# A mean per FFN matrix, its own place for the third ternary matrix, and w_o split by ScalarE and DVE in unit 0's value products

## The edit

The three means are taken one at a time, each from its own PSUM bank as soon as its |w| sum is there, and clip and round become steps of their own in the plan. The third ternary matrix is written to a place that no earlier one holds. w_o goes to the place of the token weights, is asked for once these have been transposed, and is split in four parts of two pairs in gaps 9 to 12, high half on ACT, low half on DVE; POOL has no part in it any more. The last two value-weight parts and the means get other banks, and the waits follow.

```diff
 PREP_PLAN = {
     0: [("part", 4), ("part", 5)],
     1: [("part", 6), ("part", 7), ("abs", 0)],
-    2: [("embed", 1), ("abs", 1)],
-    3: [("abs", 2), ("rows", 1), ("rows", 2), ("rows", 3)],
-    4: [("mean", 0), ("clip", 0), ("quant", 0), ("part", 8), ("part", 9)],
-    5: [("part", 10), ("part", 11), ("clip", 1), ("quant", 1)],
-    6: [("turn", 0)],
-    7: [("turn", 1), ("clip", 2), ("turn", 2)],
-    8: [("quant", 2), ("turn", 3)],
-    9: [("turn", 4)],
-    10: [("turn", 5)],
+    2: [("abs", 1), ("embed", 1), ("mean", 0), ("clip", 0)],
+    3: [("abs", 2), ("rows", 1), ("rows", 2), ("round", 0), ("rows", 3), ("mean", 1)],
+    4: [("quant", 0), ("clip", 1), ("round", 1), ("part", 8), ("part", 9), ("mean", 2)],
+    5: [("quant", 1), ("clip", 2), ("round", 2), ("part", 10), ("part", 11)],
+    6: [("quant", 2), ("turn", 0)],
+    7: [("turn", 1)],
+    8: [("turn", 2)],
+    9: [("turn", 3), ("wo", 0)],
+    10: [("turn", 4), ("wo", 1)],
+    11: [("turn", 5), ("wo", 2)],
+    12: [("wo", 3)],
 }
+WO_PARTS = 4
 PARTS = [(m, c, g) for m, g in ((0, 0), (1, 0), (0, 1), (1, 1), (2, 0), (2, 1)) for c in range(C2)]
...
             return buffer.rearrange("p a b -> p (a b)")[:, 0:8 * DIM].rearrange("p (r c) -> p r c", c=DIM)
         wq_nat = natural(q_nat[:, :, :])
-        wo_nat = ffn_nat[:, 2, :].rearrange("p (r c) -> p r c", c=DIM)
+        wo_nat = kept.tok_nat[:, :, :]
+        def wo_part(of, k):
+            return of[:, k * (PAIRS // WO_PARTS):(k + 1) * (PAIRS // WO_PARTS), :]
         qkv_nat = [wq_nat, natural(k_nat[:, :, :]), natural(pt_img_all[:, :, :])]
         x_rows = kept.late[0:XROWS, 0:3072].rearrange("r (g k) -> r g k", g=GROUPS)
         x_perm = kept.late[0:XROWS, 3072:6144].rearrange("r (g w k) -> r g w k", g=GROUPS, w=GRID)
...
         h_t = p_img[:, :, :, :].rearrange("q p e k -> q (p e k)")[:, 0:C2 * LATER * N_IMG].rearrange("q (e r) -> q e r", e=C2)
         TOK_BANKS = [bank_ad[:, 0, :], bank_ad[:, 1, :], s_ps[:, 0, :]]
         X_BANKS = [s_ps[:, 1, :], pt_ps[:, 0, :], pt_ps[:, 1, :], y_ps[:, 0, :], y_ps[:, 1, :], bank_ad[:, 0, :]]
-        PART_BANKS = [pt_ps[:, 0, :], pt_ps[:, 1, :], y_ps[:, 1, :], bank_ad[:, 0, :]] + [y_ps[:, 1, :], y_ps[:, 0, :]] * 4
+        PART_BANKS = [pt_ps[:, 0, :], pt_ps[:, 1, :], y_ps[:, 1, :], bank_ad[:, 0, :]] + [y_ps[:, 1, :], y_ps[:, 0, :]] * 3 + [s_ps[:, 1, :], y_ps[:, 1, :]]
         COLUMN_BANKS = [y_ps[:, 0, :], s_ps[:, 0, :]]
         ROW_BANKS = [bank_ad[:, 1, :], s_ps[:, 1, :], s_ps[:, 0, :], s_ps[:, 1, :]]
...
         bias_ready, stats_ready, mv_ready, eps_added, rstd_ready = names(
             "bias_ready stats_ready mv_ready eps_added rstd_ready")
         scratch = [kept.wgu_t[:, 0, :], kept.wgu_t[:, 1, :], kept.wd_t[:, :, :].rearrange("p j e -> p (j e)")]
-        ternary = [ffn_b, kept.late[:, 1024:2048].bitcast(BF16), ffn_b]
+        ternary = [ffn_b, kept.late[:, 0:1024].bitcast(BF16), kept.late[:, 1024:2048].bitcast(BF16)]
+        MEAN_BANKS = [y_ps[:, 1, :], y_ps[:, 0, :], s_ps[:, 0, :]]
         def prepared(n):
...
                     sp.dma_start(h_all[:, TILES + 1 + t:UNITS * TILES:TILES, :],
                                  data.txt.rearrange("(u s) p d -> s p u d", s=UNIT)[t, :, 1:UNITS, :]).then_inc(later_in, 16)
-                sp.wait_ge(quant_ready, 3)
+                sp.wait_ge(tok_full, 3)
                 sp.dma_start(wo_nat, data.w_o.rearrange("(r p) c -> p r c", p=P)).then_inc(wo_in, 16)
                 for n in range(UNITS + 1):
                     if n > 0:
...
                                 dst[:, j % NQ, :, :], probs[:, j % NP, :, cols],
                                 row_inv[:, j % NP, :].unsqueeze(2).to_broadcast([P, 2, cols.stop - cols.start]),
                                 ALU.mult).then_inc(ready, 1)
-                        if not last and j % 2 and j > 1:
-                            low_wo(j // 2 - 1)
                     if not last:
-                        low_wo(PAIRS - 1)
                         pool.wait_ge(eps_added, 2)
                         nc.gpsimd.tensor_tensor(ln_rstd[:, TILES:], ln_rstd[:, TILES:], half_power[:, TILES:],
                                                 ALU.pow).then_inc(rstd_ready, 1)
...
                         elif kind == "quant":
                             act.wait_ge(quant_rounded, k + 1)
-                            if k == 1:
-                                act.wait_ge(quant_ready, 1)
-                            if k == 2:
-                                act.wait_ge(prep_full, 2)
+                            act.wait_ge(quant_ready, k)
                             nc.scalar.activation(ternary[k], ffn_nat[:, k, :], ACT.Identity, bias=magic_neg[:, :]).then_inc(quant_ready, 1)
+                        elif kind == "wo":
+                            act.wait_ge(wo_in, 16)
+                            nc.scalar.activation(wo_part(kept.wo_hi, k), wo_part(wo_nat, k), ACT.Copy).then_inc(wo_hi_ready, 1)
                         elif kind == "turn" and k % 2:
                             act.wait_ge(prep_full, k + 1)
                             nc.scalar.activation(prepared(k), PREP_BANKS[k].bitcast(BF16), ACT.Copy).then_inc(prep_act, 1)
...
                             if i > 1:
                                 exps(2 * i)
                             exps(2 * i + 1)
-                        if not last and i <= PAIRS:
-                            act.wait_ge(wo_in, 16)
-                            nc.scalar.activation(kept.wo_hi[:, i - 1, :], wo_nat[:, i - 1, :], ACT.Copy).then_inc(wo_hi_ready, 1)
                     if not unit:
                         for step in LAST_PLAN:
...
                     m, c, g = PARTS[k]
                     pe.wait_ge(qkv_in[m], 16)
                     if k >= 4:
-                        pe.wait_ge(part_freed, k - 1)
+                        pe.wait_ge(part_freed, k - 1 if k < 10 else 9)
+                    if k in (8, 9):
+                        pe.wait_ge(prep_dve, k - 7)
+                    if k == 10:
+                        pe.wait_ge(rows_added, UNITS)
                     if k == 5:
                         pe.wait_ge(column_moved, 1)
                     for r in range(4):
...
                     if of.n == 0 and t == 1:
-                        pe.wait_ge(wo_parted, chunks.stop)
+                        pe.wait_ge(wo_parted, chunks.stop * WO_PARTS // PAIRS)
                     pe.wait_ge(y_lo_ready, of.after(TURNS, (0 if t == 1 else PAIRS // 2) + (chunks.stop + 1) // 2))
                     for p in chunks:
                         for lh, rh in ((0, 0), (1, 0), (0, 1)):
...
                             rows(k)
                         elif kind == "mean":
-                            pe.wait_ge(rows_added, 3)
-                            pe.wait_ge(abs_ready, 3)
+                            if k < 2:
+                                pe.wait_ge(part_freed, 7 + k)
+                            else:
+                                pe.wait_ge(rows_added, 3)
+                            pe.wait_ge(abs_ready, k + 1)
                             pe.wait_ge(ones_ready, 1)
-                            nc.tensor.matmul(s_ps[:, 0, 0:3], ones[:, :], abs_sum[:, :], start=True, stop=True).then_inc(mean_full, 1)
+                            nc.tensor.matmul(MEAN_BANKS[k][:, 0:1], ones[:, :], abs_sum[:, k:k + 1], start=True, stop=True).then_inc(mean_full, 1)
                         elif kind == "turn":
                             pe.wait_ge(quant_ready, k // 2 + 1)
-                            if k < 2:
-                                pe.wait_ge(rows_added, 3 + k)
                             if k == 0:
-                                pe.wait_ge(prep_dve, 1)
-                            if k == 2:
-                                pe.wait_ge(part_freed, len(PARTS))
-                            if k in (3, 4):
-                                pe.wait_ge(prep_dve, 1 if k == 3 else 3)
-                            elif k == 5:
+                                pe.wait_ge(prep_dve, 3)
+                            elif k < 4:
+                                pe.wait_ge(part_freed, (11, 10, 12)[k - 1])
+                            elif k == 4:
+                                pe.wait_ge(prep_dve, 5)
+                            else:
                                 pe.wait_ge(prep_act, 2)
                             bank = PREP_BANKS[k].bitcast(BF16).rearrange("p (r q) -> p r q", q=P)
                             for r in range(8):
...
                                 dve.wait_ge(prep_full, k + 1)
                                 nc.vector.tensor_copy(prepared(k), PREP_BANKS[k].bitcast(BF16)).then_inc(prep_dve, 1)
                             return
+                        if kind == "wo":
+                            dve.wait_ge(wo_hi_ready, k + 1)
+                            nc.vector.tensor_tensor(wo_part(kept.wo_lo, k), wo_part(wo_nat, k), wo_part(kept.wo_hi, k).bitcast(F32),
```

(23 more changed lines are left out.)

## The program it belongs to

```python
BATCH, N_IMG, N_TXT, DIM, HEADS, DH, INNER = 8, 36, 128, 256, 16, 64, 1024
h = patches(x) @ W.T + b + pos                       # 36 image tokens of each sample
h = concatenate([h, txt], axis=1)                    # 164 tokens
q, k, v = (einsum('ntc,hdc->nhtd', layernorm(h), w) for w in (w_q, w_k, w_v))
a = softmax(causal(q @ k.T / sqrt(DH)), axis=3)
h = h + (a @ v).reshape(n, t, -1) @ w_o
def weight_quant(w):
    scale = 1.0 / clip(mean(abs(w)), EPS)            # one mean over the whole matrix
    return clip(round(w * scale), -1, 1) / scale
def bitlinear(x, w): return act_quant(x) @ weight_quant(w).T
x = layernorm(h)
g, u = bitlinear(x, w_gate), bitlinear(x, w_up)
h = h + bitlinear(square(relu(g)) * u, w_down)
```

## Baseline

| | |
|---|---|
| median of 3 runs | 342.69 us (341.08 to 344.19) |
| profiled execution | 340.96 us, its span 339.2 us |
| PE busy | 306.7 us (90%) |
| DVE, ACT, POOL busy | 240.4, 172.0, 93.9 us |
| chain that ended last | PE 79%, DVE 8%, ACT 6%, DMA 3%, issue 2% |
| PE clock, 40 slices | 9999959799999999999999999999999999999896 |
| third "quant" on ACT | starts 58.82 us, takes 2.00 us |
| one pair of w_o, high half on ACT | 0.41 us at 74.16 us, eight of them |
| one pair of w_o, low half on POOL | 0.72 us |
| |w| and its sum on ACT, per matrix | 1.91 us and 0.20 us |
| clip, round on DVE, per matrix | 1.28 us, 1.23 us |

### Profiler output for the unedited kernel

One profiled execution on the slowest core, in us unless ns is written; L12 is line 12 of the kernel. 1 busy time (PEld: TensorE's weight loads), 2 busy tenths in 40 slices (PEclk: granted clock), 3 DMA queues, 4 the chain that ended last, 5 costly groups with the idle time before them and its releaser, 6 DMA issues.

```text
span 339.2 us, 7723 instructions
## 1 busy us (share of the span) xinstructions
PE 306.7 (90%) x2840; PEld 250.0 (74%) x2840; DVE 240.4 (71%) x724; ACT 172.0 (51%) x482; POOL 93.9 (28%) x194
## 2 busy tenths in 40 slices
PE   0799778899999999999999999999999999999464
PEld 0679776667799877778898767788988677888132
DVE  1373666269968878589587776896788767966992
ACT  1537645767621565666315657572146665640461
POOL 6010000067652011556220115553100064640121
PEclk9999959799999999999999999999999999999896
DMA  8994000500000000100000002000000020000001
GB/s 223 330 354 175 1 2 2 159 0 2 3 3 0 2 1 22 47 10 2 2 2 1 1 4 66 11 3 2 2 0 2 2 66 11 3 3 0 0 1 42
DMA packets 14565, 13.22 MB, mean 39 GB/s; under 512 B 5248, under 2 KB 13872, under 8 KB 14528
## 3 DMA queue, kind: packets, MB, share of 16 engines
q1 hardware_dynamic: 13816, 11.54, 11.2%
q10 hardware_dynamic: 712, 1.20, 1.2%
HBM read 10.21 MB, written 1.34 MB: 34 GB/s over the span
## 4 chain that ended last, share of the span: by engine, by line
PE 79%; DVE 8%; ACT 6%; DMA 3%; issue 2%; POOL 1%; SPq 0%; POOLq 0%; DVEq 0%
PE bank_ad L845 16%; PE pt_ps L845 12%; PE y_ps L1134 6%; PE pt_ps L867 5%; PE pt_ps L1107 5%; PE s_ps L900 4%; PE s_ps L867 4%; PE y_ps L1137 4%; PE s_ps L1079 3%; PE bank_ad L1079 3%; PE y_ps L923 3%; DMA late<-in_x 3%; ACT late L718 2%; PE pt_ps L1112 2%; PE y_ps L912 1%
## 5 line engine op out<-in xcount | busy, mean ns | idle before, releaser
L546 POOL TENSOR_TENSOR p_txt_n<-late,row_inv 128x256 f32<-128x256 f32 x64 | 39.2, 613 | 41.9 <-DVE row_inv L1458 41.9
L718 ACT ACTIVATE late<-s_ps,neg_max 128x164 f32<-128x164 f32 x64 | 24.8, 393 | 26.9 <-DVE neg_max L1452 21.4
L1468 DVE COPY late<-pt_ps 128x256 f32<-128x256 f32 x64 | 26.5, 415 | 8.5 <-PE pt_ps L1112 8.3
L1134 PE MATMUL y_ps<-pt_img,v_bd 72*64 72x164 f32 x256 | 30.3, 315 | 0.0
L718 ACT ACTIVATE late<-bank_ad,neg_max 128x164 f32<-128x164 f32 x64 | 24.8, 396 | 6.0 <-DVE neg_max L1452 6.0
L517 POOL TENSOR_TENSOR amax<-amax,w_coef 128x1 f32<-128x1 f32 (+1 forms) x12 | 2.3, 189 | 89.5 <-DVE late L1330 89.5
L1137 PE MATMUL y_ps<-late,v_txt 128*64 128x128 f32 x256 | 24.9, 272 | 0.0
L727 ACT ACTIVATE y_hi<-y_ps 128x328 fp32r<-128x328 f32 x32 | 14.3, 446 | 20.6 <-PE y_ps L1137 20.3
L1452 DVE TENSOR_REDUCE neg_max<-s_ps 128x2 f32<-128x328 f32 x32 | 15.8, 493 | 11.9 <-PE s_ps L1088 11.6
L1107 PE MATMUL pt_ps<-ident,p_txt_n 128*128 128x128 f32 x128 | 22.6, 291 | 0.1
L845 PE MATMUL bank_ad<-xt_hi,wqk_hi 128*128 128x328 f32 x64 | 22.0, 344 | 0.5 <-DVE xt_lo L1413 0.5
(11 more groups left out here) (226 smaller groups left out, 910.5 us busy)
## 6 DMA issues: line engine op xcount, KB each, us to landing
v_bd<-v_img SPq DMA_DIRECT2D x16, 72.0 KB
q_nat<-in_L_attn_w_q SPq DMA_DIRECT2D x1, 1024.0 KB, 12.5
k_nat<-in_L_attn_w_k SPq DMA_DIRECT2D x1, 1024.0 KB, 15.0
pt_img<-in_L_attn_w_v SPq DMA_DIRECT2D x1, 1024.0 KB, 17.1
late<-in_L_ffn_w_gate SPq DMA_DIRECT2D x1, 1024.0 KB, 11.2
late<-in_L_ffn_w_up SPq DMA_DIRECT2D x1, 1024.0 KB, 11.8
late<-in_L_ffn_w_down SPq DMA_DIRECT2D x1, 1024.0 KB, 11.4
late<-in_L_attn_w_o SPq DMA_DIRECT2D x1, 1024.0 KB, 5.7
```

What stands on the lines that cost most here:

```text
L546: nc.gpsimd.tensor_tensor(dst[:, j % NQ, :, :], probs[:, j % NP, :, cols], row_inv[:, j % NP, :].unsqueeze(2).to_broadcast([P, 2, cols.sto ...
L718: ins = nc.scalar.activation(probs[:, j % NP, h, :], score_banks[j % 2][:, h, 0:T], ACT.Exp, bias=neg_max[:, j % NP, h:h + 1], accum_out=r ...
L1134: nc.tensor.matmul(out[rows, :], v_bd[:, s, p, e, :], pt_img[:, j, :], start=True, stop=False, skip_group_check=True)
L1468: nc.vector.tensor_copy(pt_txt[:, k % NT, :], pt_ps[:, k % 2, 0:2 * P])
```

## A guess before measuring

PE sets the pace in pass 0, where preparation costs 11.0 us; 11.0 - 1.1 - 1.3 leaves 8.6, plus 0.9 for turns is 9.5, less 0.7: 342.7 - 8.8 = 333.9 us, range 331.0 to 337.5.

## Timing with the edit

New time over old: 0.9733, so faster.

| | before | after |
|---|---|---|
| median, beside each other | 341.88 us (341.05 to 344.19) | 332.69 us (331.67 to 335.89) |
| ratio | | 0.9733, interval 0.9682 to 0.9785 |
| profiled span | 339.2 us | 330.9 us |
| PE's first transposes of pass 0 | 20.89 us | 20.81 us |
| PE's first transposes of pass 1 | 103.01 us | 94.50 us |

The account below looks back on a forecast made before the run.

Parts of the forecast that it names:

- The stops: Pass 0, PE's waits for FFN weights: 3.8 us at part 10 falls to about 1.1 us, 3.0 us at third matrix goes.
- The clock behind them: Behind PE's two waits in pass 0: lower granted clock costs about 2.5 and 1.7 us of full-speed work, to be regained.
- The new wait: Before the image transposes of pass 0: ACT, with w_o split added, becomes the limit and makes PE wait some 1.3 us.
- The turns: Unit 0's turns: w_o copies leave ACT and POOL; half of 0.27 us credited in seven turns, 0.9 us gained.
- The later passes: Passes after pass 0: bound by PE, forecast not to change.
- The allowance of 0.7 us: Taken off the 9.5 us summed gain for orders on DVE that could not be seen.

## Afterwards

### Why the time fell by 9 us, and where the prediction was off

The main cause is that the ternary quantisation of the FFN weights starts and ends earlier in the first pass, so that TensorE no longer stands still for it. Two stops of TensorE, 3.83 and 2.95 us, became one of 0.78 us; its clock, 0.50 of 2.4 GHz from 45 to 50 us and 0.66 from 60 to 65 us, is 1.00 throughout the first pass; and the first pass went from 82.12 to 73.69 us. With the three means taken together again, and the first matrix's clip and round behind them, the first stop is back at 3.8 us and the pass is 4.30 us longer. With only the third ternary matrix back in the first one's place the pass is 1.10 us longer, and with only the w_o split put back in the attention turns it is 0.93 us shorter. If these add up, 8.43 + 0.93 - 4.30 - 1.10 = 3.96 us is left. In neither of the first two kernels does TensorE wait for the third matrix, so what is left is about the worth of the second stop, 2.95 us and 1.23 us of low clock behind it. The new order of rounds, quants and transposes is the likely reason, but it was not run alone, and that share stays open.

The forecast was 333.9 us, 8.8 us less than before; 332.69 us was measured, 9.2 us less in the medians and 8.43 us less in the pass. Step by step:

- **The stops.** TensorE stood still in front of the last value-weight transposes and again in front of the third matrix's transposes. The forecast said that 3.8 us fall to about 1.1 us and 3.0 us to nothing. It was 0.78 us and nothing. The quant of the third matrix was put at an end near 48.6 us; it ended at 47.98 us.
- **The clock behind them.** It was put at 2.5 and 1.7 us. From the start of the weight transposes behind the first stop to the first value products, PE took 8.37 us before and 5.48 us after, and 0.42 us of the difference is a group of transposes that moved: 2.47 us. Behind the second stop the same work took 5.18 us and takes 3.95 us: 1.23 us, so this term was 0.5 us too large. With matmuls put into both stops of the kernel before, the clock stays at 1.00 and the pass is 2.14 us shorter, less than the 3.7 us of both stretches, since a wait of 1.3 us for the second matrix appears. In the change the quants come earlier as well, that wait is absent, and the clock's worth came out whole. The Trainium skill, "TensorE: Matmul & The Clock Gate", section "What's actually happening", says that a gate sets TensorE's clock by how busy the array has lately been; by that rule filling the stops should hold the clock, and the run with filled stops agrees, at 1.00 in every stretch from 35 to 85 us.
- **The new wait.** ScalarE was forecast to hold TensorE up by 1.3 us before the image transposes, for the w_o copies among its value copies and exponentials. It is 1.17 us, and 0.2 us with w_o back in the turns. By these terms 3.05 + 2.95 + 2.47 + 1.23 - 0.96 = 8.74 us; 8.43 us was measured at the image transposes. Part of the difference is that TensorE reached its first stop 19.98 us into the pass and now reaches it after 20.47 us; two more mean products lie ahead of it, but what they cost was not measured.
- **The turns: this step failed.** The forecast credited 0.9 us for taking the w_o copies out of the turns of unit 0, from 3.25 us a turn there against 2.98 us in unit 1. The turn stayed at 3.24 us, and with w_o put back it is 3.25 us; from the image transposes to the second pass it takes 31.79 us before and after and 31.80 us with w_o put back: the copies cost nothing where they were. The difference between the units is the statistics of later units on VectorE; taken out of the turns they leave 2.93 us. The forecast had named them as the other possible reason and split the credit in two without a row that spoke for w_o. In the kernel before, the chain of waits in the turns has the statistics between the low half of a pair and the next row maximum (lines below), and no line of the w_o split.
- **The later passes** were forecast to stay. What follows the first pass took 236.2 us and takes 236.4 us.
- **The allowance of 0.7 us** for orders that could not be seen happened to offset most of the 0.9 us. That was luck, and it is why the total is nearer than its terms.

The statistics in a turn of unit 0, from the chain that ended last in the kernel before (start us, us, what):

```profile
80.67 0.40 DVE y_lo L1490
...
81.33 0.41 DVE ln_stats L1194
...
81.81 0.40 DVE neg_max L1452
```

Splitting w_o in four parts of two pairs made it cheaper on ScalarE, 4 x 0.63 = 2.5 us against 8 x 0.42 = 3.4 us, but that work had been free and now delays TensorE. The Trainium skill, "VectorE: DVE Perf Modes", section "The TRN2 errata — SBUF-src ops pay a fixed extra latency per instruction", gives such a copy a fixed part and a part per element, (224 + 256)/1.2 GHz = 0.40 us and (224 + 512)/1.2 GHz = 0.61 us as an estimate from its table; the trace, 0.42 and 0.63 us, agrees.

### What to carry to other kernels

When an engine waits for the end of a long chain of passes, look for where the chain starts: here the means of three matrices waited for the last sum although the first matrix's was there 6 us earlier, and moving two steps past each other only moved the wait (with two weight parts put ahead of the mean the pass became 2.2 us longer). Before crediting a move of work off a busy engine, find its line in the chain of waits of that stretch; w_o was not in it, and moving it cost 0.9 us where it was put. A chain can miss a cause as well, so an experiment that takes the work out decides. Time lost to a low clock can hide the next wait, so it is won in full only if what it hid goes too.

### What was not expected of the hardware

Runs of one and the same kernel differ by 4.2 us after the change (331.67 to 335.89 us) and by up to 5.3 us among the other kernels (340.62 to 345.96 us with two weight parts put first), and the start, up to pass 0, differed by nearly as much between the traces. Twelve matmuls of the first image rows, before pass 0, took 2.78 us in the kernel after, 4.47 us in the one with the three means taken together again and 5.36 us in the one with the third ternary matrix in the first one's place. Their row on the timeline of PE, in the kernel after:

```profile
14.93 2.78 PE L832 MATMUL bank_ad<-tok_t,v_txt 128*72 128x256 f32 x12 [0.88 <-ACT v_txt L628]
```

The same in the kernel with the shared place:

```profile
15.67 5.36 PE L834 MATMUL bank_ad<-tok_t,v_txt 128*72 128x256 f32 x12 [0.82 <-ACT v_txt L628]
```

The stretch that holds them, in the kernel after, then in the one with the means together, then in the one with the shared place (the last two also from 16 to 18 us):

```profile
15.00:20.00 5.00, 5.00 (x29) 4.12 (x30) 2.36 (x9) 1.08 (x2) 0.66 (x1) 1.00 1.09 346
```

```profile
15.00:20.00 5.00, 5.00 (x20) 3.25 (x20) 0.55 (x2) 0.22 (x1) 0.00 (x0) 0.66 1.10 348
...
16.00:18.00 2.00, 2.00 (x6) 1.20 (x5) 0.00 (x0) 0.00 (x0) 0.00 (x0) 0.50 1.10 348
```

```profile
15.00:20.00 5.00, 4.33 (x11) 2.53 (x12) 0.97 (x4) 0.57 (x2) 0.00 (x0) 1.00 1.10 348
...
16.00:18.00 2.00, 2.00 (x6) 1.13 (x5) 0.00 (x0) 0.00 (x0) 0.00 (x0) 1.00 1.10 346
```

With the means together the clock is 0.66 in this stretch, and the twelve matmuls take 4.47 us instead of 2.78 us. With the shared place they take 5.36 us, though the clock column says 1.00. From 16 to 18 us PE does six matmuls in both kernels, at 0.50 in the first and, by the column, at 1.00 in the second. The DMA load is the same in all three, 1.09 to 1.10. So the clock was most likely low in the second too and the column missed it; that is inferred from the durations, and no row shows it. Pass 0 then starts at 20.81, 22.40 or 24.31 us. The Trainium skill, "TensorE: Matmul & The Clock Gate", section "What's actually happening", says that how much of a kernel's start runs at the low clock varies from run to run; these runs agree, with 0.66 in one of three such stretches and 3.5 us between the three starts. For changes of about 1 us the length of a pass, taken from two of PE's marks in one trace, told more than medians of four runs.
